# |h| written tile by tile by ScalarE and merged by VectorE, in place of a maximum over groups of tiles

### Which function is being tuned?

```python
def act_quant(x):
    scale = 127.0 / jnp.clip(jnp.max(jnp.abs(x), axis=-1, keepdims=True), 1e-5, None)
    return jnp.clip(jnp.round(x * scale), -128.0, 127.0) / scale

scale = cond @ norm_w.T + 1.0
ms = jnp.mean(x * x, axis=-1, keepdims=True)
h = x * (scale[:, None, :] * jax.lax.rsqrt(ms + EPS))
val, gate = jnp.split(h @ up_w.T, 2, axis=-1)
h = val * jax.nn.gelu(gate, approximate=False)
y = act_quant(h) @ weight_quant(down_w).T      # weight_quant: to -1, 0, 1, times a scale
return y + x
```

### What does the change do?

The reductions over groups of tiles are gone. After gelu of step s, ScalarE writes |h| of tile s-1 into one new buffer `habs`, and at the end of step s VectorE takes the elementwise maximum of `habs` and m. The first merge of a batch has `habs` for both operands. ScalarE's pass over tile s waits for h of that tile and for the merge of tile s-1, since there is one buffer; the last tile's pass and merge follow behind step 15.

```diff
-    MAX_GROUPS = [(0, 4), (4, 4), (8, 4), (12, 3), (15, 1)]
-        mpart = sb("mpart", [P, T], F32)
+        habs = sb("habs", [P, T], F32)
...
+            def absolute(u, s):
+                act.wait_ge(h_ready, FT * u.i + (s + 1))
+                if not u.first or s > 0:
+                    act.wait_ge(max_ready, FT * u.i + s)
+                act.activation(habs[:, u.cols], h_tiles(u, s, 1).rearrange("p n t -> p (n t)"), ACT.Abs)\
+                   .then_inc(abs_ready, 1)
...
                 gelu(whole(0), s)
+                if s > 0:
+                    absolute(whole(0), s - 1)
                 if s + 1 < FT:
                     w_out(s + 1, 1)
...
+            absolute(whole(0), FT - 1)
...
                     if s == 3:
                         normalise(b + 1)
+                    if s > 0:
+                        absolute(whole(b), s - 1)
                     if s in XPREP_AT:
                         x_high(b + 1, XPREP_AT[s])
+                absolute(whole(b), FT - 1)
             for u in (HALF_A, HALF_B):
                 for s in range(FT):
                     gelu(u, s)
+                    if s > 0:
+                        absolute(u, s - 1)
+                absolute(u, FT - 1)
...
-                if s in MAX_AFTER:
-                    largest(u, MAX_AFTER[s])
-
-            def largest(u, j):
-
-                s, n = MAX_GROUPS[j]
-                into = mpart if j > 0 else m
-                dve.wait_ge(h_ready, FT * u.i + (s + n))
-                if j == 0 and not u.first:
+
+            def largest(u, s):
+
+                dve.wait_ge(abs_ready, FT * u.i + (s + 1))
+                if s == 0 and not u.first:
                     dve.wait_ge(amaxT_psum, u.i)
-                    dve.memset(mpart[:, 0:1], 0.0)
-                dve.tensor_reduce(into[:, u.cols], h_tiles(u, s, n).rearrange("p n t -> p t n"), AX.X, ALU.max,
-                                  apply_absolute_value=True).then_inc(max_ready, 1)
-                if j > 0:
-                    dve.wait_ge(max_ready, MAX_OPS * u.i + 2 * j)
-                    dve.tensor_tensor(m[:, u.cols], m[:, u.cols], mpart[:, u.cols], ALU.max).then_inc(max_ready, 1)
+                elif s > 0:
+                    dve.wait_ge(max_ready, FT * u.i + s)
+                new = habs[:, u.cols]
+                dve.tensor_tensor(m[:, u.cols], new, m[:, u.cols] if s > 0 else new, ALU.max).then_inc(max_ready, 1)
...
                     if s in XPREP_AT_0:
                         x_low(1, XPREP_AT_0[s])
+                if s > 0:
+                    largest(whole(0), s - 1)
+            largest(whole(0), FT - 1)
...
                     hidden(u, s)
                     behind(prev, s)
+                    if s > 0:
+                        largest(u, s - 1)
+                largest(u, FT - 1)
...
             def transpose_max(u):
-                pe.wait_ge(max_ready, MAX_OPS * u.i + MAX_OPS)
+                pe.wait_ge(max_ready, FT * u.i + FT)
```

More of the change, by code:

```diff
@@ L55, in gated_ffn_program @@
     DOWN_AFTER_IN_B = {9: 0, 11: 1}
-    MAX_GROUPS = [(0, 4), (4, 4), (8, 4), (12, 3), (15, 1)]
-    MAX_OPS = 2 * len(MAX_GROUPS) - 1
-    MAX_AFTER = {s + n - 1: j for j, (s, n) in enumerate(MAX_GROUPS)}
     WSTAGE = 3
@@ L229, in gated_ffn_program @@
         h_ready = sem("h_ready")
+        abs_ready = sem("abs_ready")
         max_ready = sem("max_ready")
@@ L656, in _ @@
                     behind(whole(b - 1), s)
+                    if s > 0:
+                        largest(whole(b), s - 1)
+                largest(whole(b), FT - 1)
             for prev, u in ((whole(LAST - 1), HALF_A), (HALF_A, HALF_B)):
```

### Where does the old version spend its time?

The page is one execution under the profiler, slowest core; times in us unless marked ns, Lnnn a source line. Parts: engine busy times, 40 slices in busy tenths (PEclk is TensorE's granted clock), DMA queues, the critical chain, the costliest instruction groups (busy, mean ns, idle before and its releaser), DMA issues.

```text
span 853.5 us, 11741 instructions
## 1 busy us (share of the span) xinstructions
PE 825.9 (97%) x4497; PEld 432.6 (51%) x4497; DVE 520.1 (61%) x746; ACT 218.2 (26%) x345; POOL 9.7 (1%) x17
## 2 busy tenths in 40 slices
PE   5998989999999999999999999999999999989995
PEld 4555544544444444444445444444444444866872
DVE  6799966843578324863368435783258633963837
ACT  5887833210042002311032100420023110110110
POOL 1000000000000000000000000000000000000000
PEclk9999999999999999999999999999999999999998
DMA  5822001001200002001020012000020010202000
GB/s 177 339 89 74 25 29 48 1 8 43 83 16 0 25 25 98 0 0 40 21 86 0 13 36 92 6 0 25 25 98 0 0 46 15 87 2 75 1 26 25
DMA packets 18935, 38.35 MB, mean 45 GB/s; under 512 B 1496, under 2 KB 2016, under 8 KB 18400
## 3 DMA queue, kind: packets, MB, share of 16 engines
q1 hardware_dynamic: 18896, 38.02, 12.6%
q10 hardware_dynamic: 16, 0.00, 0.0%
HBM read 29.63 MB, written 8.39 MB: 45 GB/s over the span
## 4 chain that ended last, share of the span: by engine, by line
PE 87%; DVE 10%; issue 1%; DMA 1%; ACT 1%; SPq 0%; DVEq 0%
PE Y L741 12%; PE V L718 12%; PE V L720 12%; PE V L719 12%; PE G L718 12%; PE G L720 12%; PE G L719 12%; DVE h L522 2%; PE X L683 1%; DVE mpart L498 1%; DVE h L484 1%; DVE whl L469 1%; DVE h L528 1%; DVE inv_w L455 1%; DMA xin<-in_x_dram 1%
## 5 line engine op out<-in xcount | busy, mean ns | idle before, releaser
L484 DVE SCALAR_TENSOR_TENSOR h<-V,c_all,g 128x512 f32<-128x512 f32 (+2 forms) x144 | 99.3, 690 | 292.2 <-PE V L720 272.2
L366 ACT ACTIVATE g<-G,c_all 128x512 f32<-128x512 f32 (+1 forms) x144 | 91.9, 638 | 496.1 <-PE G L720 483.6
L718 PE MATMUL V<-xT,wT 128*128 (+2 forms) x576 | 204.7, 355 | 3.0 <-DVE h L484 3.0
L718 PE MATMUL G<-xT,wT 128*128 (+2 forms) x576 | 204.7, 355 | 1.7 <-ACT dT L405 1.7
L720 PE MATMUL G<-xT,wT 128*128 (+2 forms) x576 | 204.7, 355 | 0.0
L719 PE MATMUL G<-xT,wT 128*128 (+2 forms) x576 | 204.7, 355 | 0.0
L720 PE MATMUL V<-xT,wT 128*128 (+2 forms) x576 | 204.7, 355 | 0.0
L719 PE MATMUL V<-xT,wT 128*128 (+2 forms) x576 | 204.7, 355 | 0.0
L741 PE MATMUL Y<-dT,q 128*128 128x512 f16 x480 | 108.5, 379 | 0.0
L718 PEld LDWEIGHTS V<-xT,wT 128*128 128x128 f16 x576 | 56.4, 98 | 55.8 <-DVE h L484 4.1
L720 PEld LDWEIGHTS V<-xT,wT 128*128 128x128 f16 x576 | 56.4, 98 | 54.3
(11 more groups left out here) (110 smaller groups left out, 413.3 us busy)
## 6 DMA issues: line engine op xcount, KB each, us to landing
wst<-in_L_cond_up_w_dram SPq DMA_DIRECT2D x16, 512.0 KB, 4.0
xin<-in_x_dram SPq DMA_DIRECT2D x8, 1024.0 KB, 5.5
xres<-in_x_dram SPq DMA_DIRECT2D x28, 256.0 KB, 4.1
out_dram<-whl SPq DMA_DIRECT2D x28, 256.0 KB, 2.0
q<-in_L_cond_down_w_dram SPq DMA_DIRECT2D x2, 1024.0 KB, 9.8
xin<-in_x_dram SPq DMA_DIRECT2D x4, 256.0 KB, 4.9
dw<-in_L_cond_down_w_dram SPq DMA_DIRECT2D x1, 1024.0 KB, 10.1
h<-in_L_cond_down_w_dram SPq DMA_DIRECT2D x1, 1024.0 KB, 10.0
```

The costliest lines, as they stand in the source:

```text
L366: act.activation(g[:, s % 2, u.cols], G[s % 2][:, u.cols], ACT.Gelu, scale=c_of(u.b, s, 1))\
L484: dve.scalar_tensor_tensor(out=h_tiles(u, s, 1).rearrange("p n t -> p (n t)"), in0=V[s % 2][:, u.cols], scalar=c_of(u.b, s, 0), in1=g[:, s ...
L718: pe.matmul(bank[:, u.cols], high, xT_tile(u.b, 0, k, u.cols), start=(k == 0), stop=False)
```

### How fast was the old version?

| What | Value |
|---|---|
| three runs | 855.95, 855.53, 855.20 us; median 855.53 |
| span of the profiled execution | 853.5 us; granted TensorE clock 0.996 |
| busy PE | 825.9 us (97%) |
| busy DVE | 520.1 us (61%) |
| busy ACT | 218.2 us (26%) |
| h of one 128x512 tile, DVE L484 | 749 ns |
| maximum over four tiles (128x2048), DVE L498 | 3702 ns |
| maximum over three tiles (128x1536), DVE L498 | 1913 ns |
| maximum over one tile, DVE L498 | 686 ns |
| merge of two 128x512 maxima, DVE L502 | 692 ns |
| PE waits for the merged maximum (L727 for L502) | 2.8 us in 3 waits |

### Did it help?

New time over old: 1.007, so slower.

The changed kernel takes 861.66 us (median of four runs, 861.38 to 862.95) against 855.74 us before, a ratio of 1.007 with an interval of 1.0056 to 1.0085: slower, by 5.9 us between the medians (the four runs before are the three above and one of 857.94 us). The times of the kernel before, here and beside the experiments, lie in two groups, 854.9 to 856.1 us and 857.1 to 858.0 us, so its median depends on how many runs fall in each; the changed kernel is above both. The profiled execution of the changed kernel has a span of 860.3 us (861.89 us as a run), 6.8 us more than the span before.

What follows compares the result with a forecast made beforehand. The prediction took TensorE, busy for 97% of the span, to bound the kernel in steady state. Its terms summed as 855.5 + 3.4 - 1.4 - 1.5 = 856.0 us, with a range of 852.6 to 859.6 us.

Steps and rivals of the forecast that it cites:

- the boundary term: At batch ends the maximum comes later behind output tile and two merges; 0.4 us at five boundaries, loss 3.4 us overall.
- The three boundaries of the last batch: At two boundaries that already waited and before the tail, TensorE loses 0.65, 0.6 and 0.15 us.
- The gain in the first half of the last batch: Seven steps on VectorE there, from 730.36 to 755.60, fall from 25.2 to 23.8 us; gain 1.4 us.
- The gain in batch 0: In batch 0, spreading the reductions mostly gives back TensorE's 2.67 us, less ScalarE's added passes; net gain 1.5 us.
- the strongest way to a slower end: ScalarE falls 2.4 us behind in batch 0, TensorE waits for weights, nothing recovered: 859.9 us; slower overall had chance 0.36.
- Freeing VectorE time: In steady state TensorE is the limit, so VectorE time alone is worth nothing there.

### Why was the prediction wrong?

The prediction was 856.0 us, no measurable change, with 852.6 to 859.6 us as its range; the time is 861.66 us, 0.7% slower than before and above that range.

**The main cause is the end of each batch.** The finished maximum of |h| reaches TensorE too late at every batch boundary, which costs about 1.25 us at each of the inner five (a period of 100.68 us against 99.42 us) and 9 us in all with the three of the last batch; gains elsewhere, 2 us of them in the first half of the last batch, leave the span 6.8 us longer. About half of that loss comes from the output tile that now stands ahead of the merges on VectorE, half from the single |h| buffer, which makes ScalarE wait for one merge before it can prepare the next. Moving the merges ahead of the output tile alone brought 857.1 us, a second buffer for |h| alone 856.8 us, and both together 851.9 us, with TensorE's waits at the inner boundaries gone and the period back at 99.37 us.

**The step that failed is the size of the boundary term.** The prediction saw the right place and the right engine, and it put the output tile, the merge of tile 14 and the merge of tile 15 in a row behind the last h of a batch, with the maximum ready at about 228.4 us at the boundary near 228 us: a stall of 0.4 us there and a loss of 3.4 us over all boundaries. It left out of that row ScalarE's pass over tile 15, the last one, as if it ran beside the output tile and the merge of tile 14. It could not: the pass waits for that merge, as the change itself says, because there is one buffer. The trace has the pass starting at 227.79 us when the merge of tile 14 ends, VectorE idle for 0.76 us, the maximum ready at 229.14 us, and TensorE's transposes of it at 229.28 us after a wait of 1.16 us. So the boundary term measured 9 us, not 3.4 us. With a second buffer that wait was 0.50 us, and in the old kernel with only its last group moved behind the output tile it was 0.42 us: that is the stall the prediction had worked out. (It gave 2.6 us from the start of the last h to the transposes before the change; the trace has 2.4 us, and the stall was worked out without it.) The three boundaries of the last batch add 1.37, 1.04 and 0.34 us, where 0.65, 0.6 and 0.15 us were counted, for the same reason.

"Perfetto Trace Analysis" in the Trainium skill (section Optimization Strategy) says that the same gap repeating on the engine that should be saturated can mean a lack of buffers. This case's traces agree: TensorE's gap of 1.16 us came back at each inner boundary, and a second buffer took it to 0.50 us. They also show the limit of that reading, since the remaining 0.50 us was the order of VectorE's own instructions.

**The gain in the first half of the last batch had the right mechanism and was larger than forecast.** There VectorE sets the pace, and seven steps were to fall from 25.2 to 23.8 us, as a merge of 0.42 us in each step replaces two reductions of about 1.94 us and one combine of 0.42 us (the prediction reads as if each of the two had a combine, but the first group of a batch has none, and the 25.2 us hold one). They took 23.27 us, a gain of 2.0 us in place of 1.4 us.

**The gain in batch 0 was over-counted.** A net gain of 1.5 us was forecast for the first batch, during which the weights are prepared: what spreading the long reductions gives back, less what a full ScalarE would take. Counted from the same weight transposes near 21 us, batch 0 became only 0.5 us shorter (107.33 against 107.85 us). With the ScalarE pass left out of batch 0 it took 104.68 us: so the spread was worth 3.2 us there, and the sixteen passes, with the waits for them, took 2.65 us of it away again. The prediction had named that loss, but its net gain left about 1.2 us for it (2.67 us lost by TensorE in one stretch, less 1.5 us).

**What the prediction held for the strongest way to a slower end was not the cause.** It was ScalarE falling behind in batch 0 with nothing recovered, 859.9 us. Batch 0 ended where it had (128.81 against 128.75 us); the loss was made behind it, once per batch.

**Freeing VectorE time was worth nothing in steady state**, as the prediction said: its busy time fell by 50.7 us, and even with the waits at the boundaries taken away the period was 99.37 us against 99.42 us. "VectorE: DVE Perf Modes" in the Trainium skill (section Rules for kernel authors) calls the reduction VectorE's slowest operation and advises to consider restructuring it. The trace agrees for four tiles at once (3.70 us against four merges of 0.69 us), not for a single tile (0.69 us, as a merge) nor for three (1.91 us ahead of their combine, less than three merges).

### What carries over to other kernels?

When work moves from one engine to two, write down the series behind the last piece of data, with every wait, those for a free buffer among them: throughput per step may have slack everywhere while the last item of each batch pays each hop in full. A single hand-over buffer makes producer and consumer alternate, and instructions that nobody waits for at once (here an output tile) belong behind those that the limiting engine waits for. Fixed so, with two buffers and the merges first, the same idea made this kernel 0.5% faster than before (851.94 us) instead of 0.7% slower (861.66 us).

### What did the runs show of the hardware?

The maximum over a strided group of tiles does not grow evenly: one tile took 0.69 us, three took 1.91 us and four took 3.70 us. On tiles of half the width the same step shows, 0.42, 1.03 and 1.92 us: four half tiles (128x1024) took as long as three whole ones (128x1536), so the step goes with the fourth tile and not with the number of elements. Why was not looked into.

TensorE's granted clock can fall after a wait of little over two microseconds, and need not. In the run with the pass left out of batch 0, TensorE stood for 2.35 us before the last batch while it waited for the maximum; the granted clock was then 0.74 over 728 to 732 us and 0.83 over 732 to 736 us, means over both levels of 2.4 and 1.2 GHz (0.50, the lower one, in each microsecond from 730 to 733 us), and from the transposes of the maximum to those of the scale it took 3.01 us. In the changed kernel the same wait of 2.35 us stood at the same place, the clock stayed at 1.00, and that stretch took 2.06 us. What decided between the two is open.
